# Reading two experts' weights in pieces over the main loop of a decoder layer

## The diff under test

SyncE's eight reads of experts 0 and 1 in iteration 5 become fourteen, one at the end of each of the iterations 2 to 15. Iterations 16 to 19 get a list of their own on every engine (`drain`). In it the steps of stages A, A0 and X0 are left out, which did not run there. SyncE's `rows` goes ahead of `row_self` and `row_cross`. ScalarE's high parts of experts 0 and 1 both stand after `ff` 0 of iteration 17 (before: expert 1's at the end of that iteration). VectorE's low parts of both stand ahead of `ff` 4 of iteration 17 (before: expert 1's at the start of iteration 18). `slot_table` stands at the end of iteration 18 (before: at the start of 19). TensorE's and GpSimd's steps keep their order.

```diff
+        PIECES = [(0, w1, 0, 1), (F, w1, 1, 2), (W1, w3, 0, 1), (W1 + F, w3, 1, 2), (2 * W1, w2, 0, 3),
+                  (2 * W1 + 3 * D, w2, 3, FT - 1), (2 * W1 + (FT - 1) * D, w2, FT - 1, FT)]
+
+        def load_piece(eng, e, n):
+            first, w, k0, k1 = PIECES[n]
+            if k1 == FT:
+                eng.dma_start(raw[e][0:FR, first:first + D], w[e, k0 * P:F, :]).then_inc(expert_in[e], 16)
+                return
+            width = D if w is w2 else F
+            eng.dma_start(raw[e][:, first:first + (k1 - k0) * width].rearrange("p (k n) -> p k n", n=width),
+                          w[e, k0 * P:k1 * P, :].rearrange("(k p) n -> p k n", p=P)).then_inc(expert_in[e], 16)
...
+        def pieces_of(e):
+
+            return 16 * (len(PIECES) if e < EARLY else 4)
+
         def expert_high(act, e, thirds=range(THIRDS)):
             for n in thirds:
-                act.wait_ge(expert_in[e], 64)
+                act.wait_ge(expert_in[e], pieces_of(e))
...
@@ SyncE
+            def expert_piece(n):
+
+                load_piece(sp, n // len(PIECES), n % len(PIECES))
+
+            def next_expert(e):
+                sp.wait_ge(expert_split, e - 1)
+                load_expert(sp, e)
+
             def body(j, i):
...
                 on(X0, load)
+                on.during(NB - 14, NB, expert_piece)
+
+            def drain(j, i):
+                on = Iteration(j, i)
+                on(C, stack_q2)
+                on(D_, rows)
+                on(B, row_self)
+                on(C, row_cross)
+                on(B, stack_k2)
+                on.at(LAST - 3, next_expert, 2)
+                on.at(LAST - 2, next_expert, 3)
...
-                if i == 5:
-                    for e in range(EARLY):
-                        load_expert(sp, e)
-                body(0, i)
-                if LAST - 3 <= i < LAST - 1:
-                    e = EARLY + i - (LAST - 3)
-                    sp.wait_ge(expert_split, e - 1)
-                    load_expert(sp, e)
-
+                (body if i < NB else drain)(0, i)
...
@@ ScalarE, body
                 on(E, ff, 0)
-                if i == LAST - 3:
-                    expert_high(act, 0)
                 on(B, exp_pair, 0)
...
                 on(E, ff, 5)
-                if i == LAST - 3:
-                    expert_high(act, 1)
@@ ScalarE, drain (the rest as in body)
+                on(E, ff, 0)
+                on.at(LAST - 3, expert_high, act, 0, (0,))
+                on.at(LAST - 3, expert_high, act, 0, (1,))
+                on.at(LAST - 3, expert_high, act, 0, (2,))
+                on.at(LAST - 3, expert_high, act, 1, (0,))
+                on.at(LAST - 3, expert_high, act, 1, (1,))
+                on.at(LAST - 3, expert_high, act, 1, (2,))
+                on(B, exp_pair, 0)
...
@@ VectorE, body
-                if i == LAST - 2:
-                    expert_low(v, 1)
-                if i == LAST - 1:
-                    slot_table()
                 link = Chain(v, before_iteration(LINKS, j, i))
...
                 on(B, x1_stats, link)
-                if i == LAST - 3:
-                    expert_low(v, 0)
                 on(E, ff, 4, link)
@@ VectorE, drain (the rest as in body)
+                on(B, x1_stats, link)
+                on.at(LAST - 3, expert_low, v, 0, (0,))
+                on.at(LAST - 3, expert_low, v, 0, (1,))
+                on.at(LAST - 3, expert_low, v, 0, (2,))
+                on.at(LAST - 3, expert_low, v, 1, (0,))
+                on.at(LAST - 3, expert_low, v, 1, (1,))
+                on.at(LAST - 3, expert_low, v, 1, (2,))
+                on(E, ff, 4, link)
...
+                on(C, attn_tile, 1, link)
+                on.at(LAST - 2, slot_table)
```

More of the change, by code:

```diff
@@ L76, in n, with __init__ @@
     def n(self, per, more):
-        return self.j * (2 * per) + (per * self.c + more)
+        return per * self.c + more
     def half(self, per, more):
-        return self.j * per + (per * (self.c // 2) + more)
+        return per * (self.c // 2) + more
 def before_iteration(per, j, i):
-    if isinstance(j, int):
-        return sum(n * min(max(i - stage, 0), NB) for stage, n in per.items())
-    return j * (2 * sum(per.values())) + sum(n * (i - stage) for stage, n in per.items())
+    return sum(n * min(max(i - stage, 0), NB) for stage, n in per.items())
 class Uses:
-    def __init__(self, order, but=()):
-        self.order = [u for u in order if u[1] not in but]
-        self.per = {s: sum(u[0] == s for u in self.order) for s, _ in self.order}
+    def __init__(self, orders, but=()):
+        self.orders = [[u for u in order if u[1] not in but] for order in orders]
+        self.per = {s: sum(u[0] == s for u in self.orders[0]) for s, _ in self.orders[0]}
     def before(self, batch, name):
-        at = self.order.index((batch.stage, name))
-        here = sum(not isinstance(batch.j, int) or live(s, batch.i) for s, _ in self.order[:at])
+        order = self.orders[batch.i >= NB]
+        here = sum(live(s, batch.i) for s, _ in order[:order.index((batch.stage, name))])
         return before_iteration(self.per, batch.j, batch.i) + here
@@ L354, in decoder_layer @@
         block = es.enter_context(nc.Block())
[L358 to L365, removed]
+        M_ORDER = [[(C, "q"), (B, "v"), (A, "q"), (B, "maxT"), (E, "xT"), (E, "route"), (B, "ctxT"), (B, "O1"),
+                    (B, "v2"), (C, "P0"), (B, "mean"), (B, "xT")],
+                    [(C, "q"), (B, "v"), (B, "maxT"), (E, "xT"), (E, "route"), (B, "ctxT"), (B, "O1"), (B, "v2"),
+                    (C, "P0"), (B, "mean"), (B, "xT")]]
@@ new lines, in decoder_layer @@
+        A_ORDER = [[(E, "attnT"), (E, "out"), (A, "xT"), (A, "k"), (C, "maxT"), (B, "O0"), (B, "k2"), (E, "rank"),
+                    (B, "T0"), (B, "T1"), (C, "P1"), (C, "T0"), (C, "T1")],
+                    [(E, "attnT"), (E, "out"), (C, "maxT"), (B, "O0"), (B, "k2"), (E, "rank"), (B, "T0"), (B, "T1"),
+                    (C, "P1"), (C, "T0"), (C, "T1")]]
+        X_ORDERS = [[[(B, "max0"), (B, "max1"), (B, "max2"), (B, "max3"), (C, "max0"), (C, "max1"), (B, "exp0"),
+                      (B, "exp1"), (B, "exp2"), (B, "exp3"), (C, "exp0"), (C, "exp1")],
+                      [(B, "max0"), (B, "max1"), (B, "max2"), (B, "max3"), (C, "max0"), (C, "max1"), (B, "exp0"),
+                       (B, "exp1"), (B, "exp2"), (B, "exp3"), (C, "exp0"), (C, "exp1")]],
+                     [[(B, "max0"), (B, "max1"), (B, "max2"), (B, "max3"), (C, "max0"), (C, "max1"), (B, "exp0"),
+                      (B, "exp1"), (B, "exp2"), (B, "exp3"), (C, "exp0"), (C, "exp1")],
+                      [(B, "max0"), (B, "max1"), (B, "max2"), (B, "max3"), (C, "max0"), (C, "max1"), (B, "exp0"),
+                       (B, "exp1"), (B, "exp2"), (B, "exp3"), (C, "exp0"), (C, "exp1")]]]
@@ L366, in decoder_layer @@
         M_FREE, M_FULL = Uses(M_ORDER), Uses(M_ORDER, ("O0", "O1", "P0", "P1"))
         A_FREE, A_FULL = Uses(A_ORDER), Uses(A_ORDER, ("O0", "O1", "P0", "P1"))
-        X = [Uses(order) for order in X_ORDERS]
+        X = [Uses(orders) for orders in X_ORDERS]
         bankA, bankM = BANKS[:, 5, :], BANKS[:, 4, :]
         def home(q, name):
-            if (q.stage, name) in A_ORDER:
+            if (q.stage, name) in A_ORDER[0]:
                 return bankA, a_full, a_free, A_FULL, A_FREE
@@ L422, in decoder_layer, with over_iterations @@
         LINKS = {A0: 1, B: 8, C: 6, E: 17, D_: 1}
-        def over_iterations(eng, body):
+        def over_iterations(eng, body, drain):
             for i in range(LAST):
-                body(0, i)
+                (body if i < NB else drain)(0, i)
         class Iteration:
@@ L436, in __call__, with at, during @@
             def __call__(self, stage, step, *args):
-                if not isinstance(self.j, int) or live(stage, self.i):
+                if live(stage, self.i):
                     step(Batch(stage, self.j, self.i), *args)
+            def at(self, when, step, *args):
+                if self.i == when:
+                    step(*args)
+            def during(self, first, end, step):
+                if first <= self.i < end:
+                    step(self.i - first)
+        PIECES = [(0, w1, 0, 1), (F, w1, 1, 2), (W1, w3, 0, 1), (W1 + F, w3, 1, 2), (2 * W1, w2, 0, 3),
[8 more added lines that the diff above has]
+                          w[e, k0 * P:k1 * P, :].rearrange("(k p) n -> p k n", p=P)).then_inc(expert_in[e], 16)
         def load_expert(eng, e):
@@ L473, in expert_low @@
             for n in thirds:
-                v.wait_ge(expert_in[e], 64)
+                v.wait_ge(expert_in[e], pieces_of(e))
                 v.wait_ge(expert_hi, THIRDS * e + n + 1)
@@ L985, in body, with drain @@
                 on(C, heads_T, 1)
-            over_iterations(pe, body)
+            def drain(j, i):
+                on = Iteration(j, i)
+                on(B, stacks_ready)
+                on(B, max_pair, 0)
+                on(B, max_pair, 1)
```

(175 more changed lines are left out.)

## The computation

```python
x = x + attn(layernorm(x), w_Q, w_K, w_V)                 # x: 16 x 256 x 256
x = x + xattn(layernorm(x), ctx, ctx, mask, Wq, bq, Wk, bk, Wv, bv, Wo, bo)
h = layernorm(x).reshape(4096, 256)
scores = h @ router_DE                                    # 4096 x 8
gates = sigmoid(top-1 score, -inf for the other experts)  # one expert for a token
routed_in = gates[:, :, None] * h                         # for each expert
mid = silu(routed_in @ w1[e]) * (routed_in @ w3[e])       # w1, w3: 256 x 704
routed = (mid @ w2[e]).sum over e                         # w2: 704 x 256
x = x + (silu(h @ ws1) * (h @ ws3)) @ ws2 + routed
```

## Where the time went without the edit

| | us |
|---|---|
| kernel, median of 3 (1143.45 to 1144.5) | 1143.84 |
| profiled execution, its own time | 1138.58 |
| its span | 1136.7 |
| TensorE matmul busy (9762 instructions) | 1001.6 (88%) |
| VectorE busy | 808.9 (71%) |
| ScalarE busy | 491.3 (43%) |
| GpSimd busy | 428.0 (38%) |

### One profiled run, no edit

How to read it: one execution, slowest core, us unless ns; L and a number is a source line. 1 busy time by engine, 2 the same in 40 slices (tenths; PEclk the granted TensorE clock), 3 DMA queues, 4 the chain that set the end, 5 groups by cost and what they waited for, 6 DMA issues and landing times. The chain is left out here.

```text
span 1136.7 us, 27274 instructions
## 1 busy us (share of the span) xinstructions
PE 1001.6 (88%) x9762; PEld 698.8 (61%) x9763; DVE 808.9 (71%) x1843; ACT 491.3 (43%) x896; POOL 428.0 (38%) x568
## 2 busy tenths in 40 slices
PE   2678899789999999999999999897768899999994
PEld 1544566556666666666766666664556567777773
DVE  4644987759788798797897887866558955555552
ACT  2245455253654645636536546354207622333231
POOL 3221254324535535445345253345342322332221
PEclk9889999979999999999999999899689999999998
DMA  6222122722313223223223132011427311112110
GB/s 186 59 69 71 44 68 76 187 65 60 84 52 86 75 48 94 76 39 89 66 66 83 47 81 74 26 36 53 152 72 256 126 57 56 55 57 62 55 42 1
DMA packets 131279, 86.78 MB, mean 76 GB/s; under 512 B 43438, under 2 KB 118847, under 8 KB 131168
## 3 DMA queue, kind: packets, MB, share of 16 engines
q1 hardware_dynamic: 124912, 70.40, 22.9%
q0 software_dynamic: 6256, 14.86, 4.3%
HBM read 58.35 MB, written 27.51 MB: 76 GB/s over the span
## 5 line engine op out<-in xcount | busy, mean ns | idle before, releaser
L1061 ACT ACTIVATE ALL<-BANKS 128x512 f16<-128x512 f32 (+5 forms) x263 | 129.5, 506 | 250.1 <-PE BANKS L638 67.1
L1365 DVE TENSOR_REDUCE ALL<-BANKS 128x4 f32<-128x1024 f32 x128 | 149.8, 1214 | 2.5 <-PE BANKS L721 2.0
L872 PE MATMUL BANKS<-ALL 128*128 128x256 f16 (+1 forms) x1152 | 145.6, 277 | 3.3 <-DVE ALL L1474 2.4
L1007 PE MATMUL BANKS<-ALL 128*128 x936 | 146.1, 313 | 1.3 <-DVE ALL L1605 1.3
L1111 ACT ACTIVATE ALL<-BANKS 128x1024 f32<-128x1024 f32 x128 | 123.5, 1017 | 23.4 <-PE BANKS L739 23.4
L872 PEld LDWEIGHTS BANKS<-ALL 128*128 128x128 f16 (+1 forms) x1152 | 108.6, 101 | 30.5 <-issue 15.4
L1007 PEld LDWEIGHTS BANKS<-ALL 128*128 128x128 f16 x936 | 91.4, 98 | 46.2 <-issue 1.7
L1758 POOL DMA_INDIRECT out<-ALL x39 | 42.3, 1083 | 187.9 <-DVE ALL L1590 183.3
L1695 POOL CAST ALL<-ALL 128x256 f16<-128x256 f32 x96 | 41.0, 427 | 190.3 <-DVE ALL L1474 190.3
L1667 POOL TENSOR_SCALAR ALL<-ALL 128x2 f32<-128x2 f32 x48 | 11.4, 238 | 236.4 <-DVE ALL L1288 236.4
L647 PE MATMUL BANKS<-ALL 128*128 128x256 f16 (+1 forms) x768 | 79.9, 259 | 21.4 <-DVE ALL L1312 13.5
(11 more groups left out here) (177 smaller groups left out, 1852.5 us busy)
## 6 DMA issues: line engine op xcount, KB each, us to landing
ALL<-qk_parts SPq DMA_DIRECT2D x192, 64.0 KB, 2.2
ALL<-in_w SPq DMA_DIRECT2D x16, 704.0 KB, 6.4
qk_parts<-ALL SPq DMA_DIRECT2D x64, 128.0 KB, 2.0
token_rows<-ALL SPq DMA_DIRECT2D x16, 512.0 KB, 3.5
ALL<-q_parts SPq DMA_DIRECT2D x96, 64.0 KB, 2.4
ALL<-in_w SPq DMA_DIRECT2D x8, 640.0 KB, 8.4
ALL<-in_x SPq DMA_DIRECT2D x16, 256.0 KB, 7.2
q_parts<-ALL SPq DMA_DIRECT2D x32, 128.0 KB
```

The source lines that it names most:

```text
L872: last = mm(BANKS[0:r, 6 + k, n * S:n * S + S], (S1, S3)[n][w][:, c, f * P:f * P + r], xTp[xp][:, c, :], start=(m == c == 0), stop=(m == 2 ...
L1007: last = mm(BANKS[:, bank + n, 0:FH], gTp[xp][:, q.ring % 2, k, :], experts[:, bass.ds(e + (w * EW + first + k * F + n * FH), FH)], start= ...
L1061: act.activation(dst, src, ACT.Copy, scale=scale).then_inc(sem_, 1)
L1365: v.tensor_reduce(m1.rearrange("p t (k g) -> p k t g", k=2)[:, :, :, g], score_banks(g).rearrange("p k (t s) -> p k t s", t=TT), AX.X, ALU ...
```

## Expected

The prediction took TensorE to bound the main loop and summed 1143.8 - 14.1 (loop) + 6.0 (drain) + 0.3 (row writes) = 1136.0 us, 8 times in 10 between 1131.0 and 1140.5.

## On the chip

Change in run time: -0.71%.

| | before | after |
|---|---|---|
| kernel, median of 20 runs each (us) | 1143.24 (1137.68 to 1146.36) | 1134.22 (1127.74 to 1143.05) |
| ratio after to before | | 0.9929, 95% interval 0.9911 to 0.9947 |
| span of the profiled execution | 1136.7 | 1129.2 |
| TensorE matmul busy | 1001.6 | 999.3 |
| mean granted TensorE clock | 0.964 | 0.967 |

The account below looks back on a forecast made before the run.

Parts of the forecast that it names:

- The burst costs 14.6 us: Main loop around iteration 5: eight weight reads delay the cross-attention query parts, costing 14.6 us including the lower clock afterwards.
- Why it cost that: Iteration 5: SyncE issues 4.46 MB of weight reads first; query parts' write, read-back and issue sit behind them in its queue.
- The pieces cost 0.5 us in all: Main loop: reads of at most 0.39 MB behind each iteration's last load, within SyncE's some 7 us spare, give back about 0.5 us.
- The drain loses 6.0 us: Iterations 17 and 18: moved expert splits add 4.1 us on ScalarE and 4.9 on VectorE, 3.0 comes back; +6.0 us.
- ScalarE's second block: Iteration 17: expert 1's high parts also ahead of ff 1 put 4.1 us more before the tanh VectorE and TensorE need.
- VectorE's block: Both low-part subtractions before ff 4 and the cross-attention tiles add 4.9 us; the block gone from iteration 18 returns 3.0 us.
- The row writes cost 0.3 us: Iterations 16 and 17: row writes now going ahead of the maxima's rows add perhaps 0.3 us.

## Looking back

### Why the prediction was right

It forecast 1136.0 us, 7.8 us less than before, between 1131.0 and 1140.5. Measured were 1134.22 us and a ratio of 0.9929, 8.1 us less. The main cause is that two experts' weights (4.32 MB), read in one iteration, delayed the round trip of the stacked cross-attention queries through DRAM, and that the same bytes spread over fourteen iterations do not: the twelve iterations from 4 to 16 went from 552.6 to 537.7 us. With the eight large reads put back in iteration 5 and the new drain kept they took 552.0 us, and the kernel 1.0050 times its time before instead of 0.9929. That the sum came within 0.3 us is luck in part: in the traces the loop gave back 14.8 us and not 14.1, the drain lost 5.5 and not 6.0, and 1.6 us that were not forecast, in the slots, made up for both. The measured 8.1 us also stand for 6.1 to 10.2.

**The burst costs 14.6 us.** Right. The prediction took it from the distances of the query parts' writes, 53.5 and 50.9 us around the burst against 44.9 us elsewhere, and 14.8 us came back in the traces. (The 44.9 hold iteration 16 with its 46.1 us; without it the period is 44.8.) The wait alone, 11.7 us, would have missed a part. In the wait the clock falls: it was granted at 1.00 (2.4 GHz) from 219 to 225 us, at 0.51 from 225 to 231 while TensorE stood idle, and still at 0.50 (1.2 GHz) up to 236.5 us with matmuls running again. From 200 to 245 us its mean was 0.85 before and 1.00 after. The windows of the kernel before, then of the one after (us, then busy us of PE, PEld, DVE, ACT, POOL, clock, DMA share, GB/s):

```profile
200.00:245.00 45.00, 31.68 (x308) 22.16 (x309) 28.95 (x62) 12.73 (x26) 12.67 (x18) 0.85 0.50 121
```

```profile
200.00:245.00 45.00, 43.32 (x491) 30.07 (x483) 37.97 (x93) 23.10 (x41) 21.06 (x31) 1.00 0.41 78
```

The timed runs fix this term less well. With the new drain in both, pieces against burst are worth 13.8 us; with the splits of the drain at their old places, the pieces are worth 9.6 us against the kernel before (ratio 0.9916, 0.9891 to 0.994). The same runs give the new drain 5.7 us beside the burst and 1.5 us beside the pieces. The total cannot tell these pairs apart, and the intervals leave it open whether the terms add up.

**Why it cost that.** Half right. The prediction put the delay on issue and queue together: the reads issued ahead, the parts behind them. Its 4.46 MB were 4.32 MB (with the reads moved to GpSimd's queue, that queue carries 19.18 MB instead of 14.86), which no term of the sum uses. SyncE's timeline before, in iteration 5:

```profile
204.59 3.99 SPq L443 DMA_DIRECT2D ALL<-in_w  x3
208.63 1.89 SPq L449 DMA_DIRECT2D ALL<-in_w  x1
210.56 5.08 SPq L443 DMA_DIRECT2D ALL<-in_w  x3
215.68 2.84 SPq L449 DMA_DIRECT2D ALL<-in_w  x1
218.98 1.86 SPq L513 DMA_DIRECT2D q_parts<-ALL  x2
228.31 2.69 SPq L521 DMA_DIRECT2D ALL<-q_parts  x6
```

Issue matters for the full burst: it ran from 204.6 to 218.5 us, and the parts went out some 8.7 us late. Another 7.0 us were lost between their write and their read-back, 9.3 us here against 2.4 in an undisturbed iteration. With one expert's reads in each of two iterations the parts went out within 1 us of their time and it still cost 6 us each. With the reads moved to GpSimd's queue the loop lost 12.9 us all the same, and the read-back came 12.5 us after the write. So the order within one queue is not needed for the delay: the DMA engines behind the queues are shared. The Trainium skill, DMA: Bandwidth & Descriptors, section "Issuing engines are not separate DMA queues", says that transfers started by different engines run on the same 16 DMA engines and interleave, and that issuing from several only saves the issuing time; the 12.5 us from write to read-back with the reads on another queue agree.

**The pieces cost 0.5 us in all.** Right in size, with a reason that holds for the issue only. The prediction counted 7 us that SyncE has to spare before the next query parts, and the issue does fit in: it takes 0.47 us, and the parts go out on time. But a piece of 352 KB takes 9.2 us to land (median), so it overlaps their round trip. SyncE's timeline after:

```profile
203.00 0.47 SPq L463 DMA_DIRECT2D ALL<-in_w  x1
210.20 0.89 SPq L543 DMA_DIRECT2D q_parts<-ALL  x2
215.13 2.90 SPq L551 DMA_DIRECT2D ALL<-q_parts  x6
```

The read-back is issued up to 5.5 us after the write, against 2.4 us in the least disturbed iterations. In this execution that costs nothing, because TensorE reaches those queries only later: 5.5 - 2.4 = 3.1 us of delay brought no wait. How thin that is two other kernels with the same pieces show, one with both of the drain's moved blocks at their old places and one with only VectorE's there: their loops took 538.9 and 540.5 us instead of 537.7. In the first the read-back of iteration 5 was issued 5.5 us after the write and TensorE waited 0.7 us, so the slack was 2.4 us there; in the second it was 6.8 us and TensorE waited 2.2:

```profile
229.84 0.44 PE L828 MATMUL BANKS<-ALL 128*128 128x308 bf16 x2 [2.22 <-DMA ALL<-q_parts]
```

So the pieces cost 0 to 2.8 us, by the execution, and the forecast 0.5 lies in that range.

**The drain loses 6.0 us.** Right in sign and nearly in size: 5.5 us in the traces, 5.7 us in the timed run with the eight large reads back and only the drain new (1.0050, 1.0024 to 1.0075), but only 1.5 us between the two timed kernels with pieces. The split over the terms was off. The prediction gave ScalarE's second block 4.1 us. With that block ahead of the shared expert's second up tile (`ff` 1) TensorE's next up part waits 6.40 instead of 2.41 us. With it alone moved, and VectorE's at its old place, the stretch from the query parts of iteration 17 to VectorE's last shared-expert sum takes 80.1 us, against 75.3 before and 77.3 with neither block moved: some 3 to 5 us. VectorE's block was forecast at a net 1.9 us, 4.9 in and 3.0 out, and adds 0.6 us: the low part of the transposed attention output (attnT) does start 2 us later, but the twelve matmuls behind it ran in 1.48 us at a granted clock of 1.00, where they took 2.74 us at 0.50 with VectorE's block at its old place. These sizes carry the noise of single traces: with all splits at their old places the stretch took 75.3 us in one execution (clock 0.84) and 77.3 in another (0.80), 2 us that neither term explains.

**The row writes cost 0.3 us.** Not isolated. Iteration 16 took 46.5 us, 0.4 more than before, both at a granted clock of 0.93. In three other kernels with the same order of writes it took 44.0 us at a clock of 1.00. An effect of the order, if there is one, is hidden under these 2 us that go with the clock.

**Not forecast.** The slots took 1.6 us more in this one execution (298.8 us against 296.7 to 297.4 in all others), at a clock of 0.97 from 880 us on, where the execution before had 1.00; no other kernel shows it, and its cause stays open.

### What to carry to other kernels

A prefetch without a deadline still has a price where it lands on a transfer that has one. Measure that price as the distance between the same instruction in successive iterations, which holds wait, clock and knock-on delays together, and spread the bytes so that the delay of each share fits the slack behind the nearest round trip; smaller reads or another queue in the same place did not help here. Work that moves off one iteration's path still has to go somewhere: look in the drain for the engine whose next step someone waits for, and put the block behind that step.

### What the runs showed of the hardware

- Two writes of 128 KB followed by their read-back took 2.4 to 4.2 us from issue to issue in iterations 6 to 16 of the kernel before, without weight reads around them. They took 9.2 and 9.8 us with 2.2 MB of weight reads ahead in the same queue, 9.3 us with 4.3 MB there, and 12.5 us with 4.3 MB coming from another queue.
- A read of 352 KB in the loop landed 9.2 us after its issue (median), although twice the size, 704 KB, took a median of 6.5 us in other stretches. From 200 to 245 us, with pieces, the DMA engines were busy for a 0.41 share of the time at 78 GB/s; in the kernel before, from 245 to 290 us without weight reads, for 0.29 at 70 GB/s. Why small reads beside small transfers are so slow wasn't tried.
- The same 12 matmuls of 128x256 took 1.48 us at a granted clock of 1.00 and 2.74 us at 0.50. Behind the same idle time of 2.41 us both occurred, in two kernels with the same drain places; over the 11 us before that idle time the clock had been 0.84 in the first and 0.71 in the second.
- The start of the kernel up to iteration 4 took from 165.4 to 172.2 us. In the slowest of these starts the granted clock was 0.77 from 60 to 90 us, against 0.92 in the execution of the kernel before (165.5 us).
